# Reordering the stages of two chained attention blocks: where the weighted sum, the head picks and the projections stand

## The chip, the cores and the metric

One core of one Trainium2 chip. The time is that of the device for one execution of the whole program, in microseconds (us). The kernel before was timed in three runs; one more view of it is a profiled execution, whose trace all rows below come from.

## What is computed

The input is x of 16 x 16 tokens by 192 channels, fp32. Two residual attention blocks follow each other, each with 12 heads of 16 channels and a group norm over 32 groups in front:

```
x = x + L0(gn(x))
x = x + L1(gn(x))
L0: q,k,v = gn(x) @ w_qkv.T + b; each is convolved by a depthwise 3x3 filter and layer-normed over its
    16 channels; attn = softmax(q*scale @ k + rel_h + rel_w); o = attn @ v + q; o @ w_proj.T + b
L1: q,k,v = gn(x) @ qkv_w + b, with a rank-16 addition to q and to v;
    attn = softmax(q*scale @ k + rel_h + rel_w); o = attn @ v; o @ proj_w + b
```

rel_h and rel_w are relative-position scores: a token's q times a table row that is chosen by the distance in y or in x. So the second block can't start before the first has its sum, and within a block the attention of each group of heads needs its own scores, maxima, exponentials, weighted sum and division.

## The kernel before

Everything is kept with channels on the partitions and the 256 tokens along the free axis. Block 0 (b = 0) holds its projected channels in five tiles: A (q of heads 0 to 7), B (k of heads 0 to 7), D (the rest of q and k), C (v of heads 0 to 7) and E (v of heads 8 to 11). TensorE (PE) convolves A and C by nine matmuls each, VectorE (DVE) convolves B and a part of D, and GpSimd (POOL) does the rest of D and all of E. Each tile is then centred (`centre_tile`, L780), squared by ScalarE (ACT) (`tile_stats`, L360), averaged over its head's channels on PE (`variance`, L771), turned into a reciprocal deviation by ACT (`tile_rstd`, L365: a Ln, then an Exp) and normalised by DVE (`normalise`, L556: two operations). C and E are turned to have tokens on the partitions (`turn`, L799) and copied into `va`, C's heads by DVE (`v_to_tokens`, L679) and E's by ACT (`v_to_tokens_e`, L470).

The attention of a block works on three groups of four heads (HG = 3), a group being two pairs. On PE one group takes these steps, each a function:

- `pick_unit` (L824), n = 0 for q and 1 for k: selects a group's heads from the tiles, four matmuls of 256 columns each (high and low parts). ACT copies q out (`move_q`), DVE copies k out (`move_k`).
- `rel_units` (L839): 64 small matmuls that give the relative-position scores. ACT copies their high part (`rel_high`, L378), DVE forms the low part (`rel_low`, L569).
- `score_pair` (L861): the scores by query, for two heads, eight matmuls. DVE takes a row maximum of each head (`maximum`, L576).
- `turn_maxima` (L879): the maxima of a group onto the free axis, two matmuls; ACT copies them (`copy_maxima`, L382).
- `pair_by_key` (L891): the scores again, by key, minus the maxima, twelve matmuls for two heads. ACT takes the exponentials (`exponentials`, L388), one operation per head.
- `weigh` (L910): the exponentials times v, eight fp32 matmuls, which the trace lists as 16 records. A column of ones in `va` gives the sums with it. ACT copies the result (`o_copy`, L393).
- `spread_sums` (L923): one fp32 matmul that spreads the sums; ACT makes the reciprocal from it by a Ln and an Exp (`group_tail`, L397), DVE multiplies (`o_norm`, L583).
- `out_project` (L935), t = 0 or 1 for the two halves of the output channels: the group's output onto the accumulator `y_ps[t]`. `q_project` (L942, block 0 only) and `add_input` (L1003) add q's part and the block's input with the bias onto the same accumulators.
- For the last group `direct_sums` (L950) makes the sums by eight fp32 matmuls of its own, and DVE normalises straight from PSUM.

Every engine's order is written out by hand in a function `stage(b, s, between)` of that engine, with s = 0, 1, 2, and `last_stage(b)` behind it. Stage s handles the scores of group s and the keys of group g = s - 1; `between` holds block-specific work that is put in at numbered places. The engines meet at semaphores alone, and each takes its instructions in the written order, so a wait holds up everything behind it. PSUM has eight banks. The picks, rel and scores rotate through four of them (`ring`: banks 6, 0, 1, 4), and `ring_free` (L809) waits until the last content of a bank has been read; a pick of the next group must thus wait for the first maxima of this one. The keys use banks 2 and 3. The weighted sums and spread sums of groups 0 and 1 are in bank 5, those of group 2 in banks 1 and 0. The accumulators `y_ps` are banks 7 and 6.

PE's order in a stage before (L960): the turn of the maxima of group g, rel of s, the first key pair of g, `weigh` of g - 1, the first score pair of s, the second key pair of g, the second score pair of s, the q pick of s + 1, the spread sums of g - 1, the k pick of s + 1. The order in `last_stage` (L1018): add_input of t = 1, the turn, the first key pair, [block 0: the turn of E], weigh of group 1, [q_project(1)], the second key pair, the spread sums of group 1, [q_project(0), add_input(0)], both projections of group 0, the direct sums and weigh of group 2, both projections of group 1 and of group 2. `warm_up` (L735) issues matmuls on a tile of zeros whose result nobody reads; some stand between the steps of both blocks.

## Time and profile before

| what | value |
|---|---|
| median of three runs | 106.75 us (105.17 to 108.04) |
| the profiled execution | 105.17 us |
| its span, first to last instruction | 103.4 us |
| PE busy | 92.7 us (90%), 1017 matmul records |
| DVE busy | 58.2 us (56%) |
| ACT busy | 47.8 us (46%) |
| POOL busy | 31.4 us (30%) |
| block 0, from its first rel on, to its end | 24.1 to 62.0 us |
| block 1, from its first rel on, to its last projection | 69.4 to 100.6 us |

Times in the rows are microseconds from the start of the span. A PE row of several matmuls gives the start of the first and the time to the modelled end of the last; matmuls overlap, so a single one of 256 columns is listed with 0.28 us though the next starts 0.12 us later. An fp32 matmul is listed as two records, an fp32r or bf16 one as a single one.

### The profile page before, as it was taken

The page shows a single profiled execution, that of the slowest core. Times are in us where ns is not written, and L with a number is a line of the kernel's source. Part 1 is how long each engine was busy: PE and PEld are TensorE (multiplying, and loading weights), DVE is VectorE, ACT ScalarE, POOL GpSimd, SP SyncE. Part 2 cuts the span into 40 slices and gives each one's busy share as a digit, 9 for nine tenths or more (in the row PEclk, how much of TensorE's full clock was granted, in tenths as well). Part 3 has the DMA queues.
Part 4 walks back from the last instruction along what each step waited for, and adds up shares of the span by engine and source line. Part 5 has one row for each costly group of instructions (what it writes and reads, how often), then busy time and mean ns, then how long its engine had stood idle before and what let it go on. Part 6 is the DMA issues. An engine that isn't in the chain of part 4 may idle for free.

```text
span 103.4 us, 2471 instructions
## 1 busy us (share of the span) xinstructions
PE 92.7 (90%) x1017; PEld 65.3 (63%) x1017; DVE 58.2 (56%) x128; ACT 47.8 (46%) x109; POOL 31.4 (30%) x47
## 2 busy tenths in 40 slices
PE   4799999999869999999699999799699899869990
PEld 1145787488657868957466654696487776845540
DVE  3449489756799689555710135434695674631130
ACT  4010192772506686188566024145136467556721
POOL 7948600299999999400000000000000000000000
PEclk9999999999999999999999999999999999999999
DMA  1999200000000000000000000000000000000002
GB/s 43 325 294 317 52 0 0 0 0 6 0 3 0 10 0 0 10 0 0 0 6 0 0 0 0 0 6 0 0 6 0 0 6 0 0 0 6 0 0 76
DMA packets 2253, 3.02 MB, mean 29 GB/s; under 512 B 369, under 2 KB 1794, under 8 KB 2242
## 3 DMA queue, kind: packets, MB, share of 16 engines
q1 hardware_dynamic: 1346, 1.44, 4.9%
q10 hardware_dynamic: 752, 1.29, 4.2%
q8 instruction: 8, 0.13, 0.6%
q0 software_dynamic: 144, 0.13, 0.5%
q14 instruction: 3, 0.02, 0.1%
HBM read 2.66 MB, written 0.20 MB: 28 GB/s over the span
## 4 chain that ended last, share of the span: by engine, by line
PE 69%; DVE 18%; ACT 5%; DMA 3%; issue 2%
PE bank L754 8%; PE bank L931 8%; DVE mx L580 7%; DVE r L573 7%; PE bank L852 6%; PE bank L765 6%; PE bank L905 6%; PE bank L874 5%; PE bank L739 4%; PE bank L919 4%; PE bank L856 3%; DMA x<-x_t 3%; PE bank L835 3%; ACT r L380 3%; PE bank L778 2%; PE bank L796 2%
## 5 line engine op out<-in xcount | busy, mean ns | idle before, releaser
L580 DVE TENSOR_REDUCE mx<-bank 128x2 fp32r<-128x512 f32 x24 | 15.1, 683 | 4.1 <-PE bank L874 4.1
L390 ACT ACTIVATE pt<-bank 128x512 f32<-128x512 f32 x24 | 13.0, 594 | 7.0 <-PE bank L905 7.0
L573 DVE SCALAR_TENSOR_TENSOR r<-r,vec,bank 64x512 fp32r<-64x512 f32 x12 | 8.9, 743 | 7.1 <-ACT r L380 7.0
L739 PE MATMUL bank<-warm 128*128 128x512 bf16 x31 | 10.7, 468 | 1.3 <-POOL warm L283 1.3
L754 PE MATMUL bank<-xn,w 96*128 96x256 f32 (+1 forms) x40 | 10.1, 443 | 0.6 <-DVE xn L553 0.6
L380 ACT ACTIVATE r<-bank 64x512 fp32r<-64x512 f32 x12 | 7.1, 590 | 7.2 <-PE bank L856 7.0
L328 POOL TENSOR_SCALAR tap_p<-pad,vec 64x256 f32<-64x256 f32 (+1 forms) x11 | 10.4, 943 | 0.0
L874 PE MATMUL bank<-k,q 64*128 64x256 f32 x48 | 6.9, 307 | 2.4 <-DVE r L573 1.8
L905 PE MATMUL bank<-q,k 64*128 64x256 f32 x48 | 8.0, 313 | 1.1 <-ACT mt L386 0.9
L765 PE MATMUL bank<-pad,taps_m 128*128 128x256 f32 x36 | 8.6, 383 | 0.0
L754 PEld LDWEIGHTS bank<-xn,w 96*128 96x128 f32 (+1 forms) x40 | 6.1, 191 | 3.7 <-issue 1.3
L835 PE MATMUL bank<-hi,pick 128*128 128x256 f32 x24 | 7.5, 337 | 0.9 <-DVE mx L580 0.8
L331 POOL TENSOR_TENSOR conv_p<-conv_p,tap_p 64x256 f32<-64x256 f32 (+1 forms) x11 | 8.0, 728 | 0.9
L874 PEld LDWEIGHTS bank<-k,q 64*128 64x128 f32 x48 | 4.7, 184 | 5.4 <-DVE r L573 5.0
L587 DVE TENSOR_TENSOR on<-os_,srec 128x256 f32<-128x256 f32 x4 | 1.7, 426 | 10.8 <-ACT srec L401 10.8
L765 PEld LDWEIGHTS bank<-pad,taps_m 128*128 128x128 f32 x36 | 7.0, 197 | 1.0
L905 PE MATMUL bank<-mt,nhot_r 64*128 64x256 f32 x48 | 7.1, 278 | 0.0
L905 PE MATMUL bank<-r,hot 64*128 64x256 f32 x48 | 7.1, 277 | 0.0
L852 PE MATMUL bank<-q,rel_w 64*64 64x32 f32 x192 | 6.6, 207 | 0.0
L852 PEld LDWEIGHTS bank<-q,rel_w 64*64 64x64 f32 x192 | 6.0, 134 | 0.8 <-issue 0.3
L919 PE MATMUL bank<-pt,va 128*32 128x256 f32 x96 | 6.4, 383 | 0.0
L905 PEld LDWEIGHTS bank<-q,k 64*128 64x128 f32 x48 | 4.9, 185 | 2.3 <-ACT mt L386 1.2
(106 smaller groups left out, 175.6 us busy)
## 6 DMA issues: line engine op xcount, KB each, us to landing
wp<-w_proj ACTq DMA_DIRECT2D x1, 576.0 KB, 7.7
w<-w_qkv SPq DMA_DIRECT2D x1, 432.0 KB, 7.9
w<-w_qkv SPq DMA_DIRECT2D x1, 288.0 KB, 4.6
cst<-consts ACTq DMA_DIRECT2D x1, 256.0 KB, 4.8
x<-x_t SPq DMA_DIRECT2D x1, 192.0 KB, 3.3
wpq<-w_proj_q ACTq DMA_DIRECT2D x1, 192.0 KB, 8.0
out_t<-x SPq DMA_DIRECT2D x2, 96.0 KB, 1.8
w<-w_qkv SPq DMA_DIRECT2D x1, 144.0 KB, 5.2
```

The costliest lines, as they stand in the source:

```text
L328: pool.tensor_scalar(tap.rearrange("p (a c) -> p a c", a=SIDE), src, w, None, ALU.mult).then_inc(p_tap, 1)
L390: act.activation(pt[:, h, :, :], key_banks[h % 2][:, :].rearrange("p (k n) -> p k n", k=QT), ACT.Exp).then_inc(exped[b], 1)
L573: dve.scalar_tensor_tensor(out=dst, in0=dst.bitcast(F32), scalar=vec[PARITY[r], MASK:MASK + 1], in1=unit_rel_src(g, r), op0=ALU.mult, op1= ...
L580: dve.tensor_reduce(mx[:, h // 4, :, 64 * (h % 2) + h % 4 // 2], ring_bank(h // 4, 4 + h % 4)[:, :].rearrange("p (q n) -> p q n", q=QT), A ...
L739: pe.matmul(to[:, :], warm[:, 0:128], warm[:, :], start=True, stop=True)
L754: mm = pe.matmul((qkv_ps if b == 0 else qkv1_ps)[i][p:p + width, :], w[:, k, col:col + width], xn[:, k, :], start=(k == 0), stop=(k == 1))
L765: mm = pe.matmul(cen_ps[t][0:r, :], taps_m[:, v, k, 0:r], pad[:, t, k // 3:k // 3 + SIDE, k % 3:k % 3 + SIDE], start=(k == 0), stop=(k == ...
L835: pe.matmul(dst, pick[:, v, i:i + 2, :], hi[:, place3[t], :], start=True, stop=False)
L852: pe.matmul(out[r][0:64, y], rel_w[rows, 2 * b, SIDE - 1 - y, 0:64], heads[r][:, y], start=True, stop=False, skip_group_check=True)
L874: mm = pe.matmul(ring_bank(g, 4 + 2 * j + r)[:, q * TOK:(q + 1) * TOK], (q2, r2)[part][rows, pair, cols], hot2[rows, :] if part else k2[ro ...
L905: mm = pe.matmul(key_banks[r][:, k * TOK:(k + 1) * TOK], weights, moving, start=(part == 0), stop=(part == 2))
L919: mm = pe.matmul(o_ps[g][32 * j:32 * j + 32, :], va[:, k, 4 * g + j, :], pt[:, 4 * g + j, k, :], start=(k == 0), stop=(k == QT - 1), skip_ ...
```

## The change

The change moves steps within the hand-written orders of PE, ACT and DVE. It adds no computation and removes none.

- PE, `stage`: both picks of group s stand at the start of stage s (for all s), and no longer at the end of stage s - 1. `spread_sums` of g - 1 stands behind them, ahead of the turn of the maxima. `weigh` of group g is the last step of stage g + 1, behind the second score pair; it was in the next stage, between the first key pair and the first score pair. In stage 2 the projection of group 0 onto y 0 stands ahead of it.
- PE, `last_stage`: the projection of group 0 onto y 1, the turn, the spread sums of group 1, the first key pair, [q_project(1)], the second key pair, both projections of group 1, the direct sums and weigh of group 2, both projections of group 2.
- PE, block 0: `variance(C)` and `centre_tile(D)` and one warm-up stand ahead of the q pick of group 1. The second lora product moves to stage 2 ahead of the turn of the maxima; `centre_tile(E)` is followed by `q_project(0)`, `variance(E)` by `add_input(0, 0)`, and `turn(E)` stands in stage 2 ahead of the second score pair. E is centred in bank 5 and no longer in bank 7, and waits for the first sums' Ln (`s_logged`) in place of `w1_set`, which stands in `q_and_e` now. `weigh` of groups 1 and 2 in block 0 waits for both copies into `va`; the same wait is gone from `q_project(0)` and `add_input(0, 0)`.
- PE, block 1: the warm-ups stand in other places, eight before and after.
- ACT: the copy of a group's weighted sum is the last step of its stage; Ln and Exp of group g - 1's sums stand behind `move_q` in the stage, in the last stage those of group 1 between the two pairs of exponentials. E's statistics, deviation and copy to `va` each stand one place earlier in stage 2 or move into it.
- DVE: the first group's `o_norm` is in stage 2, ahead of the maxima; E is normalised there too, ahead of the maxima.

```diff
--- before.py
+++ after.py
@@ -162,9 +162,9 @@
 
         qkv_ps = [bank[i][:, 0:TOK] for i in range(5)]
         qkv1_ps = [bank[i][:, 0:TOK] for i in (0, 3, 5)]
-        cen_ps = {t: bank[i][:, 0:TOK] for t, i in ((A, 0), (B, 5), (C, 2), (D, 7), (E, 7))}
-        var_ps = {t: bank[i][:, 0:TOK] for t, i in ((A, 1), (B, 1), (C, 3), (D, 3), (E, 7))}
-        turn_ps, group_ps, v_ps = {C: bank[5], E: bank[7]}, bank[4][0:HALF], bank[7]
+        cen_ps = {t: bank[i][:, 0:TOK] for t, i in ((A, 0), (B, 5), (C, 2), (D, 7), (E, 5))}
+        var_ps = {t: bank[i][:, 0:TOK] for t, i in ((A, 1), (B, 1), (C, 3), (D, 3), (E, 5))}
+        turn_ps, group_ps, v_ps = bank[5], bank[4][0:HALF], bank[7]
 
         ident = cst[:, ID0:ID0 + 128]
         centre = cst[:, CEN0:CEN0 + 128]
@@ -404,6 +404,8 @@
 
                 g = s - 1
                 move_q(b, s)
+                if g >= 1:
+                    group_tail(b, g - 1)
                 if 0 in between:
                     between[0]()
                 if g >= 0:
@@ -415,8 +417,6 @@
                 if g >= 0:
                     exponentials(b, 4 * g)
                     exponentials(b, 4 * g + 1)
-                if g >= 1:
-                    o_copy(b, g - 1)
                 if 2 in between:
                     between[2]()
                 if g >= 0:
@@ -424,18 +424,16 @@
                     exponentials(b, 4 * g + 3)
                 if 3 in between:
                     between[3]()
+                if g >= 0:
+                    o_copy(b, g)
 
             def last_stage(b):
                 copy_maxima(b, HG - 1)
-                group_tail(b, HG - 3)
                 exponentials(b, 4 * (HG - 1))
                 exponentials(b, 4 * (HG - 1) + 1)
-                o_copy(b, HG - 2)
-                if b == 0:
-                    v_to_tokens_e()
+                group_tail(b, HG - 2)
                 exponentials(b, 4 * (HG - 1) + 2)
                 exponentials(b, 4 * (HG - 1) + 3)
-                group_tail(b, HG - 2)
                 group_tail(b, HG - 1)
 
             def copy_lora():
@@ -471,7 +469,7 @@
                 act.wait_ge(v_turned, 2)
                 act.wait_ge(ones_set, 1)
                 act.activation(va[:, :, 8:12, 0:HD],
-                               turn_ps[E][:, 0:QT * HD * 4].rearrange("p (q h c) -> p q h c", q=QT, c=HD), ACT.Copy).then_inc(v_set[0], 1)
+                               turn_ps[:, 0:QT * HD * 4].rearrange("p (q h c) -> p q h c", q=QT, c=HD), ACT.Copy).then_inc(v_set[0], 1)
 
 
             group_rstd(0)
@@ -490,7 +488,7 @@
             tile_rstd(B)
             stage(0, 0, {0: lambda: high(B), 1: lambda: tile_stats(C), 2: lambda: tile_rstd(C), 3: lambda: tile_stats(D)})
             stage(0, 1, {0: lambda: tile_rstd(D), 1: lambda: high(D)})
-            stage(0, 2, {2: stats_e, 3: lambda: tile_rstd(E)})
+            stage(0, 2, {1: stats_e, 2: lambda: tile_rstd(E), 3: v_to_tokens_e})
             last_stage(0)
 
 
@@ -601,6 +599,8 @@
                 rel_low(b, s, 1)
                 if late_k(b, s):
                     move_k(b, s)
+                if s >= 2:
+                    o_norm(b, s - 2)
                 if 2 in between:
                     between[2]()
                 maximum(b, 4 * s)
@@ -681,7 +681,7 @@
                 dve.wait_ge(ones_set, 1)
                 dve.wait_ge(v_turned, 1)
                 dve.tensor_copy(va[:, :, 0:8, 0:HD],
-                                turn_ps[C][:, 0:QT * HD * 8].rearrange("p (q h c) -> p q h c", q=QT, c=HD)).then_inc(v_set[0], 1)
+                                turn_ps[:, 0:QT * HD * 8].rearrange("p (q h c) -> p q h c", q=QT, c=HD)).then_inc(v_set[0], 1)
 
             def low_d_and_v():
                 low(D)
@@ -691,9 +691,7 @@
             stage(0, 0, {0: k_in, 2: lambda: taps(D, 2, 4), 3: lambda: taps(D, 4, D_SPLIT)})
             normalise(C)
             stage(0, 1, {1: lambda: normalise(D), 2: low_d_and_v})
-            stage(0, 2, {1: lambda: add_lora(1)})
-            normalise(E)
-            o_norm(0, HG - 3)
+            stage(0, 2, {1: lambda: add_lora(1), 2: lambda: normalise(E)})
             o_norm(0, HG - 2)
             o_norm(0, HG - 1)
 
@@ -722,7 +720,6 @@
             low1(D)
             stage(1, 1, {1: v_in})
             stage(1, 2)
-            o_norm(1, HG - 3)
             o_norm(1, HG - 2)
             o_norm(1, HG - 1)
 
@@ -790,7 +787,7 @@
                     parts = [conv[:, 1, :], conv_p[:, 0, :]]
                 else:
                     pe.wait_ge(p_sum, 2 * TAPS - D_SPLIT)
-                    pe.wait_ge(w1_set, 2)
+                    pe.wait_ge(s_logged[0], 1)
                     parts = [conv_p[0:64, 1, :]]
                 for n, part in enumerate(parts):
                     mm = pe.matmul(cen_ps[t][0:r], centre[0:r, 0:r], part, start=(n == 0), stop=(n == len(parts) - 1))
@@ -802,7 +799,7 @@
                 if t == C:
                     pe.wait_ge(full_set, n_cen[B])
                 for q in range(QT):
-                    mm = pe.transpose(turn_ps[t][:, q * r:(q + 1) * r], full[0:r, t, q * 128:(q + 1) * 128],
+                    mm = pe.transpose(turn_ps[:, q * r:(q + 1) * r], full[0:r, t, q * 128:(q + 1) * 128],
                                       ident[0:r, 0:r])
                 mm.then_inc(v_turned, 1)
 
@@ -909,7 +906,7 @@
 
             def weigh(b, g):
                 pe.wait_ge(exped[b], 4 * g + 4)
-                pe.wait_ge(v_set[b], 1 if b == 0 and g < HG - 1 else 2)
+                pe.wait_ge(v_set[b], 1 if b == 0 and g == 0 else 2)
                 if b == 1 and g == 0:
                     pe.wait_ge(lo_set[1], 3)
                 if g == 1:
@@ -942,8 +939,6 @@
             def q_project(t):
 
                 pe.wait_ge(d_wpq, 16)
-                if t == 0:
-                    pe.wait_ge(v_set[0], 2)
                 for k, (tile, r) in enumerate(((A, 128), (D, 64))):
                     onto_y(0, t, wpq[0:r, k, t * HALF:(t + 1) * HALF], full[0:r, tile, :])
 
@@ -960,12 +955,13 @@
             def stage(b, s, between={}):
 
                 g = s - 1
-                if s == 0:
-                    pick_unit(b, s, 0)
+                pick_unit(b, s, 0)
                 if 0 in between:
                     between[0]()
-                if s == 0 and not late_k(b, s):
+                if not late_k(b, s):
                     pick_unit(b, s, 1)
+                if g >= 1:
+                    spread_sums(b, g - 1)
                 if 1 in between:
                     between[1]()
                 if g >= 0:
@@ -979,8 +975,6 @@
                     pair_by_key(b, g, 0)
                 if 3 in between:
                     between[3]()
-                if g >= 1:
-                    weigh(b, g - 1)
                 if 4 in between:
                     between[4]()
                 score_pair(b, s, 0)
@@ -989,16 +983,10 @@
                 if 5 in between:
                     between[5]()
                 score_pair(b, s, 1)
-                if s < HG - 1:
-                    pick_unit(b, s + 1, 0)
-                if 6 in between:
-                    between[6]()
                 if g >= 1:
-                    spread_sums(b, g - 1)
-                if s < HG - 1:
-                    pick_unit(b, s + 1, 1)
-                if 7 in between:
-                    between[7]()
+                    out_project(b, g - 1, 0)
+                if g >= 0:
+                    weigh(b, g)
 
             def add_input(b, t):
 
@@ -1006,8 +994,6 @@
                     pe.wait_ge(add_set, 1)
                     pe.wait_ge(d_bias, 16)
                     pe.wait_ge(x_ones, 2)
-                    if t == 0:
-                        pe.wait_ge(v_set[0], 2)
                 else:
                     pe.wait_ge(x_set, 2)
                     pe.wait_ge(v_set[1], 2)
@@ -1018,24 +1004,17 @@
             def last_stage(b):
                 g = HG - 1
                 add_input(b, 1)
+                out_project(b, 0, 1)
                 turn_maxima(b, g)
+                spread_sums(b, g - 1)
                 pair_by_key(b, g, 0)
-                if b == 0:
-                    turn(E)
-                weigh(b, g - 1)
                 if b == 0:
                     q_project(1)
                 pair_by_key(b, g, 1)
-                spread_sums(b, g - 1)
-                if b == 0:
-                    q_project(0)
-                    add_input(0, 0)
-                out_project(b, 0, 0)
-                out_project(b, 0, 1)
+                out_project(b, 1, 0)
+                out_project(b, 1, 1)
                 direct_sums(b, g)
                 weigh(b, g)
-                out_project(b, 1, 0)
-                out_project(b, 1, 1)
                 out_project(b, 2, 0)
                 out_project(b, 2, 1)
 
@@ -1077,17 +1056,21 @@
             variance(B)
             convolve(C, 1, 0, 2)
 
-            def c_and_d():
-                variance(C)
-                centre_tile(D)
-
-            def d_variance():
-                variance(D)
-                warm_up(1, bank[5])
-
-            stage(0, 0, {0: lambda: convolve(C, 1, 2, 5), 4: lambda: convolve(C, 1, 5, TAPS), 6: c_and_d, 7: lambda: warm_up(1, bank[5])})
-            stage(0, 1, {1: d_variance, 3: lambda: turn(C), 4: lambda: lora_second(0), 6: lambda: lora_second(1)})
-            stage(0, 2, {2: lambda: centre_tile(E), 5: lambda: variance(E)})
+            def q_and_e():
+                pe.wait_ge(w1_set, 2)
+                centre_tile(E)
+                q_project(0)
+
+            def x_and_e():
+                variance(E)
+                add_input(0, 0)
+
+            stage(0, 0, {0: lambda: convolve(C, 1, 2, 5), 4: lambda: convolve(C, 1, 5, TAPS)})
+            variance(C)
+            centre_tile(D)
+            warm_up(1, bank[5])
+            stage(0, 1, {0: lambda: variance(D), 1: lambda: warm_up(1, bank[5]), 3: lambda: turn(C), 4: lambda: lora_second(0)})
+            stage(0, 2, {1: lambda: lora_second(1), 2: q_and_e, 3: x_and_e, 5: lambda: turn(E)})
             last_stage(0)
 
 
@@ -1110,8 +1093,8 @@
                     mm.then_inc(v_proj, 1)
 
             project_v(0)
-            stage(1, 0, {0: lambda: project_v(1), 4: project_rest, 6: lambda: warm_up(2, bank[2]), 7: lambda: warm_up(2, bank[2])})
-            stage(1, 1, {3: lambda: add_input(1, 0), 4: lambda: warm_up(2, bank[5])})
+            stage(1, 0, {0: lambda: project_v(1), 4: project_rest, 5: lambda: warm_up(1, bank[2])})
+            stage(1, 1, {0: lambda: warm_up(2, bank[2]), 1: lambda: warm_up(3, bank[2]), 3: lambda: add_input(1, 0)})
             stage(1, 2)
             last_stage(1)
```

## Rows read from the trace of the kernel before

**Rows 1.** The page's slices: granted TensorE clock in tenths of full speed.
```profile
PEclk9999999999999999999999999999999999999999
```

**Rows 2.** Busy time in stretches: start:end, length, each engine's busy us, granted clock.
```profile
26.40:62.04 35.64, 33.40 (x398) 24.09 (x397) 21.58 (x38) 18.78 (x42) 15.51 (x21) 1.00 0.01 2
...
69.41:100.65 31.24, 28.20 (x434) 20.52 (x434) 16.50 (x28) 15.64 (x32) 0.00 (x0) 1.00 0.01 2
```

**Rows 3.** The chain of waits, block 1: start, us, engine, line.
```profile
76.93 1.03 PE bank L852 x32
...
84.36 1.03 PE bank L852 x32
...
85.40 0.56 PE bank L856 x32
...
88.14 0.79 PE bank L874 x8
...
88.92 2.49 DVE mx L580 x4
...
91.46 0.35 PE bank L887 x2
```

**Rows 4.** Timeline of PE, block 1: start, us, line, operation [idle before].
```profile
82.56 0.39 PE L835 MATMUL bank<-hi,pick 128*128 128x256 f32 x1
...
83.50 0.28 PE L836 MATMUL bank<-lo,pick 128*128 128x256 f32 x1
...
86.62 1.07 PE L919 MATMUL bank<-pt,va 128*32 128x256 f32 x16
...
89.99 0.70 PE L925 MATMUL bank<-os_,cst 128*128 128x256 f32 x2
...
90.52 0.60 PE L931 MATMUL bank<-x,add_w 97*96 97x256 f32 x2
```

**Rows 5.** Timeline of ACT, block 1.
```profile
89.63 1.08 ACT L390 ACTIVATE pt<-bank 128x512 f32<-128x512 f32 x2 [1.09 <-PE bank L905]
...
92.11 0.37 ACT L399 ACTIVATE slog<-bank 128x256 f32<-128x256 f32 x1
```

**Rows 6.** Timeline of PE, the end of block 1.
```profile
94.41 0.38 PE L905 MATMUL bank<-q,k 64*128 64x256 f32 x2 [0.17 <-ACT pt L390]
...
96.81 1.07 PE L956 MATMUL bank<-pt,ones 128*32 128x256 f32 x16
...
97.69 1.05 PE L919 MATMUL bank<-pt,va 128*32 128x256 f32 x16
...
98.67 1.97 PE L931 MATMUL bank<-on,wp 128*96 128x256 f32 x8
```

**Rows 7.** Timeline of block 0: PE, then one row of ACT and one of DVE.
```profile
30.54 0.38 PE L835 MATMUL bank<-hi,pick 128*128 128x256 f32 x1 [0.53 <-DVE mx L580]
...
34.21 1.10 PE L852 MATMUL bank<-q,rel_w 64*64 64x32 f32 x32
...
36.92 0.89 PE L1058 MATMUL bank<-lo_w,lo_t 16*96 16x192 f32 x4
...
42.24 1.10 PE L852 MATMUL bank<-q,rel_w 64*64 64x32 f32 x32
...
50.34 0.34 PE L887 MATMUL bank<-ident_r,mx 128*66 128x128 f32 x2 [0.32 <-DVE mx L580]
...
55.61 1.19 PE L931 MATMUL bank<-full,wpq 128*96 128x256 f32 x4
...
48.73 0.46 ACT L368 ACTIVATE lnl<-bank,vec 64x256 f32<-64x256 f32 x1
...
50.32 0.42 DVE L559 TENSOR_TENSOR nrm<-cen_e,rstd 64x256 f32<-64x256 f32 x1
```

**Rows 8.** Timeline of PE: warm-up matmuls at the start and between the blocks.
```profile
1.30 3.17 PE L739 MATMUL bank<-warm 128*128 128x512 bf16 x7 [1.30 <-POOL warm L283]
...
61.87 1.24 PE L739 MATMUL bank<-warm 128*128 128x512 bf16 x5
```

## The prediction

> **What bounds the kernel now.** I read the stretches first. In block 0 from its first relative-position product on, PE is busy 33.40 of 35.64 us; in block 1 it is 28.20 of 31.24 [rows 2], at the full granted clock throughout [rows 1]. So PE is nearly full, yet the chain of waits doesn't run along PE alone. In block 1 a stage repeats: 64 small matmuls for the relative positions (rel), ACT's copies and DVE's subtractions of their result, the first score pair 3.78 us after rel's start (84.36 to 88.14), four row maxima of DVE for 2.49 us, then the turn of the maxima (L887) at 91.46 [rows 3]. One stage is 84.36 - 76.93 = 7.43 us. Everything else of PE lies in the two shadows of that chain: both picks run at 82.56 to 83.8, under the maxima, and weigh at 86.62 to 87.7, under the ACT and DVE work on rel; so does the spread of the sums at 89.99 under the next maxima [rows 4]. The turn comes at once when the last maximum is out, and rel right behind it. That order is the thing to look at, because PE takes its groups as they are written.
>
> **Prices.** A pick is four records 0.12 apart, 0.47 us (eight of them lie between 82.56 and 83.78); a group's first record is 0.11 longer than a following one (0.39 against 0.28), which I take as the cost of changing between the fp32r groups and the fp32 ones [rows 4]. rel is 1.60 (84.36 to 85.96) [rows 3]. By the same 0.12 a score pair is 0.47, a key pair 0.71, the turn 0.24. weigh is 1.00, the spread 0.53 (89.99 to 90.52) [rows 4]. An output projection is 0.43 of useful PE time, for eight records take 1.97 with a wait among them; the direct sums are 0.88 (96.81 to 97.69) [rows 6]. add_input goes by the same two-pass record count as the spread, 0.53. q_project is 1.1, lora_second 0.82 net of its last record's tail [rows 7]. Two exponentials end at 89.63 + 1.08 = 90.71, 2.57 us after the score pair started [rows 3, 5].
>
> **The change, block 1** (times of the execution before, its own frame). The warm-ups are the same eight in number, but three instead of two stand last before the turn: rel of stage 1 starts at 76.93 + 0.23 = 77.16. Score pair: + 3.78 = 80.94. The last two exponentials: + 2.57 = 83.51. Here the change adds a wait: weigh(0) now stands last in the stage and waits for these exponentials, with both picks, the spread, the turn and rel of the next stage queued behind it, and ACT and DVE waiting for those. weigh ends at 84.53, the picks at 85.58 (0.11 + 0.94), the spread at 86.22 (0.11 + 0.53; ACT's output copy, some 0.4 us, is over by then under the picks), the turn at 86.57. So rel of stage 2 starts 2.21 us later than 84.36. The maxima end 3.27 us after the score pair, at 84.21, and hide only the first 0.7 us of this. What goes away, weigh between the key pair and the score pair, cost nothing where it was: it ended at 87.7, and the score pair started at 88.14 when DVE was done [rows 3, 4]. DVE's new place for the first normalisation is free too: the operation of 0.4 us fits ahead of the first maximum, which waits for the score pair. ACT's Ln of the first sums (0.37) and the Exp of the same size behind it, 0.82 us with the hand-over [rows 5], fit ahead of rel's end.
>
> Stage 2: score pair at 90.35, exponentials over at 92.92; one projection is under them. weigh(1) ends at 93.94, add_input at 94.47, a projection at 94.90, and the turn starts at 95.01 against 91.46: + 3.55. The maxima are over at 93.62 and no longer decide.
>
> The tail gives some back. Before, turn to second key pair took 94.41 - 91.46 = 2.95 us [rows 3, 6]. Now the spread of group 1 stands between turn and key pair, 0.64 us under ACT's copy of the maxima, which hides all but 0.2: second key pair at 95.01 + 3.15 = 98.16. weigh(1) is no longer here, but before it only filled PE's wait for the exponentials (0.17 idle was left) [rows 6]. ACT now does Ln and Exp of group 1 (0.82) between the exponential pairs; norm of 0.42 by DVE, then the two projections of group 1, 0.97, end at 100.37, just behind the last exponentials. Direct sums and weigh run to 100.37 + 0.88 + 1.05 = 102.30, norm to 102.86, the last two projections to 103.85. Before they ended at 98.67 + 1.97 = 100.64 with four projections behind weigh [rows 6]; the two that moved ahead save 0.35 net over the tail. Block 1: **+3.2**.
>
> **Block 0.** PE has more of its own here. The pick at 30.54 lay in a wait for DVE's taps (0.53 idle before it) [rows 7]; now variance C is done early, the centring of D still waits for the same taps, and the pick follows: + 0.58, rel at 34.79. Score pair 38.6, exponentials 41.2, weigh 42.2, picks 43.25, spread 43.9, lora_second 44.7, turn 45.05: rel of stage 2 at 45.05 against 42.24, + 2.8 [rows 7]. Behind rel (1.6): centring E 0.57, q_project 1.1, key pair 0.82, variance E 0.55, add_input 0.53, score pair at 50.3. q_project and add_input are moved up from the tail, no work added. Then a second new wait: turn(E) stands ahead of the second score pair and needs E normalised, that is the exponentials 4 and 5 (over at 50.25), ACT's two operations from 0.46 us each and DVE's two of 0.42 [rows 7]: 52.05, while PE was through at 51.6. The four maxima are queued behind that normalisation on DVE. Second score pair to 52.85, projection 53.4, weigh 54.4, add_input and projection 55.35, turn at 55.45 against 50.34: + 5.1. From there before it took 62.04 - 50.34 = 11.7. Now weigh(1), q_project(0), add_input(0) and two projections are out of it; by the prices above turn and spread end at 56.35, key pair 57.15, q_project 58.35, key pair 59.15, the norm of group 1 is there at 59.7, its projections 60.65, direct sums 61.55, weigh 62.6, norm 63.15, projections 64.15. Block 0: **+2.1**.
>
> The cross-check is PE's idle time: no matmul is added or dropped in the whole kernel, so block 0 can lose only by new idle and more changes of kind. It had 35.64 - 33.40 = 2.24 idle [rows 2]; new are about 0.6 (taps D), 0.8 (exponentials ahead of weigh(0)), 0.45 (turn E), 0.5 (norm of group 1).
>
> **Sum.** 2.1 + 3.2 = +5.3 us. The profiled execution took 105.17 us (span 103.40 and 1.77 around it), which is the lowest of three runs; on it the sum makes 110.5, on the median of 106.75 it makes 112.0. Three runs spread over 2.7% don't say which is nearer, so I take the middle, 111.3. **Bounds of the terms:** if the changes of kind cost nothing (about twelve places on the path of 0.11) and the new waits of block 0 are absorbed, the sum is 5.3 - 1.3 - 1.5 = 2.5. If every new switch costs double and block 0's waits add instead of overlapping, it is 5.3 + 1.3 + 1.2 = 7.8. The operations themselves all stand in the trace; what it doesn't show is weigh running beside the maxima, and I bound that by nothing and by 0.5 us a place.
>
> **Rivals.** *PE's total decides.* The work on PE is unchanged, block 0 is 94% busy [rows 2], so the waits only change places and the time stays within 2%: 106.8, up to 108.8 if part of block 1's loss remains. For it: block 0's fill. Against: in block 1 the turn and rel follow the last maximum directly [rows 3], and each 1 us put ahead of them is 1 us of the stage. The Trainium skill states a rule that says this, in Trace analysis, section "Identifying Performance Opportunities": improvement generally means improving the most-contended engine. By that rule alone this change would move nothing, 106.8.
>
> *Faster.* The mechanism is weigh under the maxima: its place is the end of each stage. For that weigh, picks and spread, 1.0 + 1.05 + 0.64 = 2.7 us, would have to fit between the last exponentials and the last maximum. Then block 0's idle of 2.24 is filled and block 1 keeps the tail's 0.35: 106.75 - 2.6 = 104.2. It decides from 2.7 us of room; by the steps above there is 84.21 - 83.51 = 0.7, so it is 2.0 short.
>
> *The clock falls.* The longest idle of PE in the new order is 90.35 less the end of the key pair at 88.9, 1.45 us in stage 2, where weigh stood. Before, weigh's end at 87.69 left 0.45 there [rows 3, 4], at full clock [rows 1]. Warm-ups at the start were 0.45 us apart, seven in 3.17, and five took 1.24 between the blocks [rows 8]: half speed doubles PE's share. A stage holds some 6.7 us of PE work (28.20 / 31.24 of 7.43 [rows 2]); half of it at half speed costs 3.3 more, 114.6, and all of it 118.0. The Trainium skill names such a mechanism in TensorE: Matmul & The Clock Gate, section "A second HAM failure mode: psum-queue depth-cycling": short idles between matmul groups can make the clock swing.
>
> That the change doesn't do what it says I leave out: each engine's order is the written one.
>
> **Chances.** Forecast, both blocks lose: 0.75, own range 108.9 to 114. Clock falls too: 0.05. Within 2%: 0.11. Faster: 0.09. A measurement of this kernel can tell about 2% from no change, so slower 0.80, same 0.11, faster 0.09. The range leaves out the faster case, most of the unchanged one and the far end of the clock: 107.5 to 115.0; its low end is the sum's low bound of 2.5 on the lowest run, its high end 7.8 on the median with a little over.
>
> **What would show it.** Right: in block 1, L919 ahead of the picks with PE waiting for ACT L390 before it; rel of stage 2 about 9.4 us after rel of stage 1 (7.43 before); the turn of the last stage 8.4 us after it (7.1 before); L559 for E ending later than the first score pair of stage 2; PE's busy time unchanged to 1 us and its idle up by some 5. Wrong: weigh starting before the maxima are half through, rel at the old distance, or the tail behind the last turn shorter by over 2 us in block 1.

## The result and the profile after

The kernel after takes 111.28 us in the median of four runs (110.63 to 113.84), the kernel before 105.96 in the median of four (104.98 to 108.04); the ratio is 1.057, with a 95% interval of 1.048 to 1.066. It is slower. A kernel's executions fall into a faster and a slower group, and a ratio in this document compares only the fast ones of both kernels, so it is not the quotient of the medians. The profiled execution took 111.16 us, with a span of 109.4.

The page of the kernel after, parts 1 and 2 (compare [rows 1]):

```profile
PE 94.7 (87%) x1017; PEld 65.6 (60%) x1017; DVE 58.1 (53%) x128; ACT 48.3 (44%) x109; POOL 31.5 (29%) x47
...
PEclk9999999999999999999999999999999999999999
```

PE has as many records as before and is busy for 2 us more in a span that is 6 us longer; the granted clock is full here too. Where the 6.0 us lie, two stretches tell: S0, from block 0's first score pair to the end of its last projection, and S1, from block 1's first rel to the end of its last projection. Busy time in these stretches, kernel after (start:end, length, busy PE, PEld, DVE, ACT, POOL, granted clock; compare [rows 2]):

```profile
29.94:65.08 35.14, 32.04 (x389) 22.45 (x390) 19.09 (x35) 18.10 (x40) 13.33 (x19) 1.00 0.01 2
72.45:106.64 34.19, 28.44 (x435) 20.37 (x434) 16.59 (x28) 15.81 (x32) 0.00 (x0) 1.00 0.01 1
```

and the kernel before:

```profile
28.79:62.04 33.25, 31.65 (x389) 22.87 (x390) 19.30 (x35) 17.81 (x40) 13.20 (x19) 1.00 0.01 2
69.41:100.65 31.24, 28.20 (x434) 20.52 (x434) 16.50 (x28) 15.64 (x32) 0.00 (x0) 1.00 0.01 2
```

S0 grew by 1.89 us, of which 1.50 are PE's idle time (3.10 against 1.60); S1 grew by 2.95, of which 2.71 are idle (5.75 against 3.04). Together 4.84. The other 1.15 us of the span are gone before S0 begins, in code that the change leaves alone; the section on the hardware shows it.

The chain of waits of the kernel after in block 1 (start, us, engine, line; compare [rows 3]):

```profile
80.33 1.04 PE bank L849 x32
...
85.61 1.08 ACT pt L390 x2
...
86.74 1.07 PE bank L916 x16
87.81 0.31 PE bank L832
...
88.97 0.43 PE bank L922 x2
89.40 0.12 PE bank L884 x2
89.52 1.03 PE bank L849 x32
...
93.30 0.74 PE bank L871 x8
```

From one rel to the next it is 89.52 - 80.33 = 9.19 us, 7.43 before. DVE's maxima have left the chain. In their place stand the exponentials of ACT, then weigh (L916), the picks (L832, L833), the spread (L922) and the turn (L884), all in a row ahead of rel. From rel to the score pair it is 3.78 as before.

The timeline of PE, kernel after, block 1 (compare [rows 4] and [rows 6]; idle before in brackets):

```profile
86.74 1.07 PE L916 MATMUL bank<-pt,va 128*32 128x256 f32 x16 [0.70 <-ACT pt L390]
...
93.30 0.39 PE L871 MATMUL bank<-k,q 64*128 64x256 f32 x2 [1.43 <-DVE r L571]
...
100.75 0.39 PE L902 MATMUL bank<-q,k 64*128 64x256 f32 x2 [1.17 <-ACT pt L390]
...
101.94 1.10 PE L928 MATMUL bank<-on,wp 128*96 128x256 f32 x4 [0.21 <-DVE on L585]
...
105.52 1.10 PE L928 MATMUL bank<-on,wp 128*96 128x256 f32 x4 [0.62 <-DVE on L585]
```

These are the new idle times: 0.70 ahead of weigh, 1.43 where weigh used to run behind rel (0.44 was left there before), 1.17 in the last stage where weigh of group 1 used to run (0.17 before), and 0.21 and 0.62 where the last projections wait for DVE's norms (none before). The waits for DVE's maxima and ACT's copy ahead of and behind the turns (0.25, 0.34 and 0.47 before) are gone. The same in block 0 (compare [rows 7]):

```profile
32.79 0.70 PE L793 MATMUL bank<-conv,cst 128*128 128x256 f32 x2 [1.01 <-DVE conv L650]
...
42.32 1.07 PE L916 MATMUL bank<-pt,va 128*32 128x256 f32 x16 [0.71 <-ACT pt L390]
...
45.99 1.10 PE L849 MATMUL bank<-q,rel_w 64*64 64x32 f32 x32
...
52.96 0.27 PE L802 MATMUL bank<-cst,full 64*128 64x64 f32 x1 [0.30 <-DVE full L559]
```

### The profile page after: what moved, and what is told of

Read it like the earlier page. It is cut to its first block, busy times and chain, and to the rows that moved or that the text cites. A ratio compares the mean times of both kernels' runs of the same rounds, so it can differ in the third digit from the quotient of the medians.

```text
span 109.4 us, 2469 instructions
## 1 busy us (share of the span) xinstructions
PE 94.7 (87%) x1017; PEld 65.6 (60%) x1017; DVE 58.1 (53%) x128; ACT 48.3 (44%) x109; POOL 31.5 (29%) x47
## 4 chain that ended last, share of the span: by engine, by line
PE 67%; DVE 14%; ACT 11%; DMA 3%; issue 2%; DVEq 0%
PE bank L751 8%; PE bank L928 7%; PE bank L762 7%; DVE r L571 7%; ACT pt L390 6%; PE bank L849 6%; PE bank L916 6%; PE bank L902 5%; PE bank L736 4%; PE bank L871 4%; PE bank L832 3%; PE bank L853 3%; DMA x<-x_t 3%; ACT r L380 3%; PE bank L833 2%; PE bank L793 2%
## 5 line engine op out<-in xcount | busy, mean ns | idle before, releaser
L762 PE MATMUL bank<-pad,taps_m 128*128 128x256 f32 x36 | 9.9, 428 | 0.0
L762 PEld LDWEIGHTS bank<-pad,taps_m 128*128 128x128 f32 x36 | 7.9, 223 | 1.4
L928 PE MATMUL bank<-on,wp 128*96 128x256 f32 x24 | 7.0, 398 | 1.7 <-DVE on L585 1.7
L916 PE MATMUL bank<-pt,va 128*32 128x256 f32 x96 | 6.4, 383 | 1.5 <-ACT pt L390 1.4
L832 PE MATMUL bank<-hi,pick 128*128 128x256 f32 x24 | 7.5, 338 | 0.0
L565 DVE CAST k<-bank 128x512 fp32r<-128x512 f32 x6 | 4.1, 690 | 5.1 <-PE bank L833 5.0
```

What stands on the lines that cost most here:

```text
L762: mm = pe.matmul(cen_ps[t][0:r, :], taps_m[:, v, k, 0:r], pad[:, t, k // 3:k // 3 + SIDE, k % 3:k % 3 + SIDE], start=(k == 0), stop=(k == ...
L832: pe.matmul(dst, pick[:, v, i:i + 2, :], hi[:, place3[t], :], start=True, stop=False)
L916: mm = pe.matmul(o_ps[g][32 * j:32 * j + 32, :], va[:, k, 4 * g + j, :], pt[:, 4 * g + j, k, :], start=(k == 0), stop=(k == QT - 1), skip_ ...
L928: mm = pe.matmul(y_ps[t], weights, moving, start=first_y[b][t], stop=stop, skip_group_check=True)
```

## The experiments

Single times scatter by some 5% from execution to execution (102.93 to 108.35 us for the kernel before), so the traces' stretches S0 and S1 decide here and the times only stand beside them. S1 is read below from rel's start on the timeline, by which it is 31.30 before and 34.24 after.

**One block at a time.** The kernel after with block 1's orders put back (`stage1` and `last_stage1` are the functions of before, on PE, ACT and DVE; the diff shows PE's calls):

```diff
-            stage(1, 0, {0: lambda: project_v(1), 4: project_rest, 5: lambda: warm_up(1, bank[2])})
+            stage1(1, 0, {0: lambda: project_v(1), 4: project_rest, 6: lambda: warm_up(2, bank[2]), 7: lambda: warm_up(2, bank[2])})
...
-            last_stage(1)
+            last_stage1(1)
```

> The kernel after with block 1's orders (PE, ACT, DVE) put back to those of before; block 0 stays new. Two stretches are read: S0, from block 0's first score pair to the end of its last projection (33.25 us before, 35.14 after), and S1, from block 1's first rel to the end of its last projection (31.24 before, 34.19 after). My theory, that each block pays by its own waits: S0 35.1, S1 31.2, ratio to before about 1.02. Rival A, that PE's fill absorbs block 0's loss and all comes from block 1: ratio 1.00, S0 about 33.3. Rival B, that the loss of the profiled execution is partly in the start (the first convolution ended 1.15 us later there, in code that the change doesn't touch) and belongs to the change: the first score pair starts at 29.9 again, not at 28.8.

Measured: S0 35.09, S1 31.30, the median 108.32 us against 105.0 for the kernel before beside it, ratio 1.010 (0.990 to 1.030), which can't tell 1.00 from 1.02. Rel to rel in block 1 is back at 7.43, in the timeline of PE of this kernel:

```profile
80.04 1.10 PE L911 MATMUL bank<-q,rel_w 64*64 64x32 f32 x32
...
87.20 0.34 PE L946 MATMUL bank<-ident_r,mx 128*66 128x128 f32 x2 [0.25 <-DVE mx L616]
87.47 1.10 PE L911 MATMUL bank<-q,rel_w 64*64 64x32 f32 x32
```

The turn waits for DVE's maximum again, and rel follows at once. Block 0 keeps its loss, so rival A is out: PE's fill does not absorb it. The first score pair still starts at 30.13, but rival B is out all the same: other kernels with the new order in block 0 start it at 28.54 and 28.69 (the tail's order put back, the turn of E late), as early as the kernel before (28.79 and 28.63). The other way round, the kernel before with block 1's orders made new (`stage1` and `last_stage1` are those of after):

```diff
-            stage(1, 1, {3: lambda: add_input(1, 0), 4: lambda: warm_up(2, bank[5])})
+            stage1(1, 1, {0: lambda: warm_up(2, bank[2]), 1: lambda: warm_up(3, bank[2]), 3: lambda: add_input(1, 0)})
...
```

> The kernel before with block 1's orders alone made those of after. My theory: S0 33.25, S1 34.2, ratio to before about 1.028. Rival A (only block 1 pays): ratio 1.05. If the two blocks' costs depend on each other, the two ratios of this run and the one with block 1 put back don't multiply to the whole change's 1.057.

Measured: rel to rel in block 1 is 9.18, as after. The sizes of S0 and S1 can't be read, for the granted clock fell in block 0 and again behind rel of stage 2. S0 is 34.81 with an order that takes 33.25 elsewhere, and S1 is 35.52. From the page and the timeline of PE of this kernel:

```profile
PEclk9999999999999999589999999999999998599999
```

```profile
91.92 0.58 PE L934 MATMUL bank<-k,q 64*128 64x256 f32 x2 [1.43 <-DVE r L609]
```

The second fall comes at the end of the new idle time: the granted clock is 1.00 up to 91.5 us, 0.90 from there to 92.0 and 0.50 on to 95.0. That is where the rival of the falling clock had it, and S1 is 1.28 us longer than the 34.24 of the same order at full clock. The median is 111.25 against 105.0 for the kernel before beside it, 6.25 us more, where the traces size block 1's part at 2.95. Whether the two costs multiply is not shown by this.

**Which of the moved steps costs.** The kernel after with both picks ahead of weigh:

```diff
-                pick_unit(b, s, 0)
+                if s == 0:
+                    pick_unit(b, s, 0)
...
                 if g >= 1:
                     out_project(b, g - 1, 0)
+                if s < HG - 1:
+                    pick_unit(b, s + 1, 0)
+                    pick_unit(b, s + 1, 1)
                 if g >= 0:
                     weigh(b, g)
```

> The kernel after with both picks of the next group put back ahead of the weighed sum, where they wait for nothing but the first maxima. My theory, that what costs is the work between the exponentials and the next rel: in block 1 the weighed sum of stage 1 starts 0.1 to 0.2 later, its idle wait of 0.70 is filled by the picks, and rel of stage 2 comes 8.4 us after rel of stage 1 (9.19 after, 7.43 before); S1 33.4, S0 33.5 to 34.2 (the picks of group 1 fill the wait for D's taps, 1.01 idle), ratio about 1.035. Rival: the weighed sum under the maxima costs all of it (PE contention with DVE's reads, or the wait for the exponentials alone): rel to rel stays above 9, ratio 1.055.

Measured: rel to rel 9.16, S1 34.22, median 111.27 us (before beside it 105.0), ratio 1.066 (1.052 to 1.081). My expectation missed, and the rival's wording did not fit either. The picks did fill the wait ahead of weigh, which started 6.84 us after rel (6.48 after), 0.36 later and not 0.1 to 0.2; but two things that the picks had covered appeared behind it. In block 0 the forecast gain failed too: with the clock at 1.00, from the first score pair to rel of stage 2 it is 16.30 us, 16.05 after. S0 as a whole is 39.39, with the clock at about half from 48 to 60 us. Timeline of this kernel, PE and ACT:

```profile
90.56 1.07 PE L916 MATMUL bank<-pt,va 128*32 128x256 f32 x16
...
91.70 0.38 ACT L395 ACTIVATE os_<-bank 128x256 f32<-128x256 f32 x1 [1.56 <-PE bank L916]
91.98 0.59 ACT L375 ACTIVATE q<-bank 128x512 fp32r<-128x512 f32 x1
92.13 0.70 PE L922 MATMUL bank<-os_,cst 128*128 128x256 f32 x2 [0.50 <-ACT os_ L395]
92.48 0.47 PE L884 MATMUL bank<-ident_r,mx 128*66 128x128 f32 x2
...
92.88 1.10 PE L849 MATMUL bank<-q,rel_w 64*64 64x32 f32 x32
```

The spread stands idle 0.50 for ACT's copy of weigh's result, and that copy is also ahead of ACT's copy of q (L375), though q was picked by 90.2 already. So rel comes no earlier. Next, the spread of block 1 behind rel as well:

```diff
-                if g >= 1:
+                if g >= 1 and b == 0:
                     spread_sums(b, g - 1)
...
                 rel_units(b, s)
+                if g >= 1 and b == 1:
+                    spread_sums(b, g - 1)
...
-                if g >= 1:
+                if g >= 1 and b == 0:
                     group_tail(b, g - 1)
...
                 rel_high(b, s, 1)
+                if g >= 1 and b == 1:
+                    group_tail(b, g - 1)
```

> As the run with the picks back, and in block 1 the spread of the sums of group 0 is put behind rel, with ACT's Ln and Exp behind its copies of rel. My theory: another 0.5 us off rel to rel in block 1 (7.9), S1 32.9, ratio about 1.03; what is left of rel to rel over 7.43 is the weighed sum alone. Rival: ACT's Ln and Exp ahead of the exponentials delay these by 0.8 and the gain is lost at the stage's end, S1 33.4 or more.

Measured: rel to rel 8.90, not 7.9; median 112.07 us, ratio 1.073 (1.058 to 1.088). The timeline of PE of this kernel says at rel what is left:

```profile
92.26 0.93 PE L851 MATMUL bank<-q,rel_w 64*64 64x32 f32 x26 [0.72 <-ACT q L375]
```

S1 is 34.97, but the granted clock fell to 0.50 in it, between 95 and 98.5 us, so this trace doesn't decide the rival about its end. Then ACT's order alone was changed on top:

```diff
                 move_q(b, s)
+                if g >= 1:
+                    o_copy(b, g - 1)
...
                 if 3 in between:
                     between[3]()
-                if g >= 0:
-                    o_copy(b, g)
```

(the last stage begins with the copy of group 1 likewise)

> As the run with picks and spread back, and ACT copies q of the next stage before it copies the weighed sum. In that run rel of stage 2 stood 0.72 us idle for ACT's copy of q, which was queued behind the copy of the weighed sum. If ACT's order is what took the picks' gain, rel to rel in block 1 falls from 8.90 to 8.1 (weighed sum over at +7.8, turn 0.3), leaving 0.7 over the 7.43 of before for the weighed sum. If it isn't, it stays at 8.9.

Measured: rel to rel 8.11, where 8.1 was forecast; S1 33.57; median 111.64 us against 106.63, ratio 1.074 (1.069 to 1.079). The times don't show the gain: the kernel after, timed beside it, has 1.058. Timeline of this kernel, ACT and PE:

```profile
87.03 0.60 ACT L375 ACTIVATE q<-bank 128x512 fp32r<-128x512 f32 x1
...
87.40 1.07 PE L919 MATMUL bank<-pt,va 128*32 128x256 f32 x16
...
88.40 0.34 PE L887 MATMUL bank<-ident_r,mx 128*66 128x128 f32 x2
88.54 0.38 ACT L395 ACTIVATE os_<-bank 128x256 f32<-128x256 f32 x1 [0.91 <-PE bank L919]
88.67 1.11 PE L852 MATMUL bank<-q,rel_w 64*64 64x32 f32 x32
```

Now q is copied while PE weighs, the turn follows weigh, and rel follows the turn. DVE's last maximum is out 7.11 us after rel, as before (7.12), and the turn comes 7.84 after rel instead of 7.16. The 1.76 us of a stage of block 1 (9.19 - 7.43) are thus split: 0.68 by weigh itself beside the maxima (8.11 - 7.43), and 1.08 by the picks and the spread behind it, which come free only together, and only when ACT copies q first. Block 0 of this kernel has the picks ahead and ACT's q first but the spread still ahead of the turn, and nothing came free there: rel of stage 1 to rel of stage 2 is 10.31, 10.13 after. Of the 1.08 in block 1 only 0.67 reach its end (S1 34.24 to 33.57): from rel of stage 2 to the last turn it is 8.64 instead of 8.22, at full clock. ACT's Ln and Exp now stand ahead of the exponentials, and PE's second key pair waits 0.16 for these. That is the loss at the stage's end which the rival of the run before named (S1 33.4 or more), though it takes only a part of the gain.

**Block 0's second wait.** The turn of E behind the second score pair, and E's normalisation between the maxima:

```diff
-            stage(0, 2, {1: lambda: add_lora(1), 2: lambda: normalise(E)})
+            stage(0, 2, {1: lambda: add_lora(1), 3: lambda: normalise(E)})
...
                 score_pair(b, s, 1)
+                if 6 in between:
+                    between[6]()
...
-            stage(0, 2, {1: lambda: lora_second(1), 2: q_and_e, 3: x_and_e, 5: lambda: turn(E)})
+            stage(0, 2, {1: lambda: lora_second(1), 2: q_and_e, 3: x_and_e, 6: lambda: turn(E)})
```

> The kernel after with the turn of E behind the second score pair of stage 2 and DVE's normalisation of E between the second and third maximum. My theory: PE no longer waits 0.3 us before the second score pair, the turn of E waits instead until 52.3 + 0.4 in the after's frame, and block 0 gains 0.3 us at most (rel of stage 2 to the last turn 10.1 after, 9.8 to 10.1 here; S0 34.8 to 35.1). Rival, that the maxima held up behind DVE's normalisation set the stage's end: the gain is 0.8 or more. Slices with a granted clock under 1.00 are left out of the reading.

Measured: nothing that tells the two apart. The granted clock was at 0.50 through most of this stage, and rel to the last turn is 14.2 us. Median 113.35 us against 106.67. The trace of the kernel after answers the rival instead: the four maxima are over at 52.83 + 2.47 = 55.30, PE has no idle time from the turn of E (52.96) to the last turn at 56.12, and so the maxima don't set the stage's end. This wait costs its 0.30 us of idle at most. The rest of block 0's loss is read from its trace, and no run takes it apart.

**The tail.** The order of before for the last stage's end:

```diff
                 exponentials(b, 4 * (HG - 1) + 1)
-                group_tail(b, HG - 2)
                 exponentials(b, 4 * (HG - 1) + 2)
                 exponentials(b, 4 * (HG - 1) + 3)
+                group_tail(b, HG - 2)
...
-                out_project(b, 1, 0)
-                out_project(b, 1, 1)
                 direct_sums(b, g)
                 weigh(b, g)
+                out_project(b, 1, 0)
+                out_project(b, 1, 1)
```

> The kernel after with the tail's order put back: ACT's Ln and Exp of group 1 behind the last exponentials, both projections of group 1 behind weigh of group 2. My theory: the direct sums start 0.6 to 1.0 earlier, the projections fill PE's wait of 0.62 for DVE's norm, and of the 0.9 moved behind some 0.3 to 0.4 stays: S1 34.0 to 34.3 (34.24 after), so this part of the change is worth nothing either way within 0.3. Rival, that the new tail order is what gave back 0.57 us of block 1's loss: S1 34.8.

Measured: in block 0, with the clock at 1.00, from the last turn to the end of the projections 67.80 - 58.73 = 9.07 us, 8.96 after (65.08 - 56.12). Undoing this part costs 0.11: it is nearly neutral, as my theory had it. In block 1 the granted clock fell to 0.50 at 105.0 us, again inside an idle time of PE (1.17 us, from 104.45 to 105.62), so S1 (35.70) says nothing of the order. Median 113.07 us against 106.67.

**The clock.** Both kernels once more on one chip.

> The kernel before, unchanged, for its trace and times beside the next one. Each theory of the reordering expects S0 33.25, S1 31.2 and rel to rel 7.43 in block 1 wherever the granted clock is 1.00, and a ratio of 1. What is open is how much the first 30 us and the granted clock vary from execution to execution: if the clock falls for some slices here too, with the old order, then the falls aren't made by the change's idle times alone.

Measured: median 106.5 us, ratio 0.999 (0.991 to 1.008). S1 is 31.30. S0 is 36.31 instead of 33.25, with the order of before, and the stretches of this trace show why (columns as above, the granted clock is the number behind POOL's):

```profile
41.00:42.00 1.00, 1.00 (x9) 0.75 (x7) 0.49 (x1) 0.19 (x1) 0.95 (x3) 1.00 0.00 0
42.00:43.00 1.00, 1.00 (x35) 0.93 (x33) 0.92 (x2) 0.38 (x1) 0.50 (x2) 1.00 0.07 16
43.00:44.00 1.00, 1.00 (x41) 0.88 (x38) 0.23 (x1) 0.25 (x1) 0.00 (x0) 0.84 0.03 8
44.00:50.00 6.00, 6.00 (x48) 3.83 (x46) 2.10 (x4) 2.93 (x7) 0.00 (x0) 0.50 0.00 0
```

This fall is of another kind than the one in block 1 above: PE was busy without a gap when the clock went to its 1.2 GHz level, and the small matmuls of rel were running. A weigh took 1.93 us in it instead of 1.07.

> The kernel after, unchanged, on the same chip. My theory: S0 35.1, S1 34.2 where the clock stays 1.00, so 4.85 us over before, ratio 1.046 if the starts are alike. The clock rival: the idle of 1.43 in stage 2 of block 1 makes the clock fall in the slices behind it, S1 goes over 35.5, and the mean granted clock of the timed runs is lower than that of the kernel before.

Measured: median 112.89 us against 106.63, ratio 1.058 (1.049 to 1.067). S1 is 34.24, the same as in the first trace of it: the idle of 1.43 us did not make the clock fall in this execution. S0 is 37.73, and here too the clock fell in block 0, between 48 and 55 us. In the series up to this one, 29 timed runs of the kernel before have a mean of 105.64 us at a mean granted clock of 0.983, 11 of the kernel after 111.76 at 0.974. What is missing to 1.00, times the span, is the most that it can cost: 0.017 x 104 = 1.8 us and 0.026 x 110 = 2.9. So of the 6.1 us between the means the clock can have brought 1.1, and 5.0 are left for the order, where the traces show 4.84.

Five warm-up matmuls in the longest new idle time:

```diff
+            def fill():
+                pe.wait_ge(moved_k[1], 3)
+                warm_up(5, bank[0])
+
-            stage(1, 2)
+            stage(1, 2, {3: fill})
```

> The kernel after with five warm-up matmuls (1.1 us) in the longest new idle time, 1.43 us between the key pair and the score pair of stage 2 in block 1. My theory: they cost nothing and gain nothing in S1 (34.2 where the clock is 1.00). The clock rival: filling the idle keeps the granted clock up, the mean clock of the timed runs rises from 0.974 to before's 0.983 and the times fall by 1 us. The trace of the kernel before taken again speaks against it: there the clock fell to 0.50 at 43.8 us behind 4 us in which PE was never idle for more than 0.03 us.

Measured: S1 34.23, median 112.1 us against 106.67, mean granted clock of six runs 0.974. They neither cost nor bring anything, and the mean clock is that of the kernel after (0.974). A cost that falls on one execution in several, as in the kernel before with block 1's order made new, would not show in six runs.

**A version on the side of the kernel before.** Its last stage has gaps of 0.32 and 0.47 us around the turn in block 0. Both blocks' gaps filled (`q_project(t, which)` issues only the named one of its two matmuls; the last lines are ACT's order):

```diff
                 add_input(b, 1)
+                if b == 0:
+                    q_project(1, (0,))
                 turn_maxima(b, g)
+                if b == 0:
+                    q_project(1, (1,))
+                else:
+                    out_project(b, 0, 0)
                 pair_by_key(b, g, 0)
...
-                    q_project(1)
...
-                out_project(b, 0, 0)
+                    out_project(b, 0, 0)
...
+                if b == 1:
+                    group_tail(b, HG - 3)
                 copy_maxima(b, HG - 1)
-                group_tail(b, HG - 3)
+                if b == 0:
+                    group_tail(b, HG - 3)
```

> The kernel before, with PE's gaps in the last stage filled: in block 0 the two matmuls of q_project(1) stand to the left and right of the turn of the maxima (0.32 and 0.47 idle there), in block 1 one projection of group 0 stands behind that turn, with ACT's Ln and Exp of group 0 ahead of its copy of the maxima. Theory that the last stage is bound by PE's total: from the last turn to the end 0.5 to 0.8 us less in block 0 and 0.3 less in block 1, ratio 0.99. Rival, that the tail is a chain through ACT's exponentials: nothing in block 0, ratio 1.00, and later exponentials in block 1 make it longer by up to 0.4.

Measured: median 105.34 us against 106.63. From the last turn to the end it is 10.83 us in block 0 (11.70 before) and 9.36 in block 1 (9.18 before). Each forecast holds in one block: filling the gaps pays in block 0, as it must if PE's total bounds that tail, and makes block 1's tail longer, as it must if that one runs through ACT's exponentials. So block 0's part alone, against the kernel before:

```diff
                 add_input(b, 1)
+                if b == 0:
+                    q_project(1, (0,))
                 turn_maxima(b, g)
+                if b == 0:
+                    q_project(1, (1,))
                 pair_by_key(b, g, 0)
...
                 weigh(b, g - 1)
-                if b == 0:
-                    q_project(1)
```

> The kernel before with block 0's part of the gap filling alone: the two matmuls of q_project(1) left and right of the last turn of the maxima. In the run with both blocks' parts the last turn to the end took 10.83 us in block 0 (11.70 before) and 9.36 in block 1 (9.18 before). If the parts add, this kernel has 10.8 and 9.2 and beats the kernel before by 0.85 us (ratio 0.992) and that one by 0.15; if block 0's figure came from a fallen clock somewhere ahead of the turn, it stays at 11.7.

Measured: 10.81 and 9.19. The row of the first of these stretches, by the windows of this kernel, and the timeline of PE in it:

```profile
53.09:63.90 10.81, 10.76 (x99) 6.69 (x100) 2.48 (x6) 5.29 (x13) 0.00 (x0) 1.00 0.01 2
```

```profile
52.62 0.60 PE L931 MATMUL bank<-full,wpq 128*96 128x256 f32 x2
53.09 0.34 PE L887 MATMUL bank<-ident_r,mx 128*66 128x128 f32 x2
53.36 0.67 PE L931 MATMUL bank<-full,wpq 64*96 64x256 f32 x2
53.90 0.39 PE L905 MATMUL bank<-q,k 64*128 64x256 f32 x2
```

No gap is left around the turn (L887) and the clock is full. Rel to the last turn doesn't grow: 11.13 against 11.15 in the second trace of the kernel before, with a like fall of the clock in both; S0 is 35.41 against 36.31. The median is 105.27 us against 106.67 beside it. The 0.9 us are shown by the traces; in the times they are smaller than the scatter.

## Why the prediction was right, and where it was not

*The forecast time* was 111.3 for a measured 111.28. That it met so closely is luck: the base lay between two, the errors in the terms partly cancel, and the measured difference of the medians (5.3) holds 0.5 us beyond the 4.84 that the reordering is worth in the traces. Starts and the clock differ by more than that from execution to execution, and I had not priced them into the likeliest case.

*Where the time went.* Each part's change by the chains of waits, in us (block 0 from its first score pair, block 1 from its first rel):

| part | block 1: forecast, measured | block 0: forecast, measured |
|---|---|---|
| up to rel of stage 1 | +0.23, +0.36 | +0.58, +0.50 |
| rel of stage 1 to rel of stage 2 | +1.98, +1.76 | +2.23, +2.10 |
| rel of stage 2 to the last turn | +1.34, +1.40 | +2.30, +2.38 |
| the last turn to the end | -0.34, -0.57 | -3.00, -3.09 |
| sum | +3.21, +2.95 | +2.11, +1.89 |

*Block 1.* The step "here the change adds a wait" is shown by the chain above and by the run with block 1 put back. Up to rel of stage 2 four terms were off and cancel but for 0.09: weigh ended 0.24 later than forecast and the picks took 0.11 more, the spread took 0.21 less and the turn 0.23 less, for in these chains a turn takes 0.35 behind a wait and 0.12 behind other work. The tail gave back more than forecast, 0.57: the turn was again 0.23 shorter, and the spread, sized 0.2, delayed nothing, for from the end of the last turn to the second key pair it is 2.61 us in both kernels. The direct sums with weigh were right (1.94, forecast 1.93); the last norm and projections took 1.73 where I had 1.55.

*Block 0.* The wait for D's taps is 1.01, 0.48 more than the idle that stood at that place before (forecast about 0.6), the one for the exponentials 0.71 (0.8), the one for the turn of E 0.30 (0.45), the one for the norm of group 1 0.21 (0.5). The list left out 0.62 for the last norm, and the idle around the last turn that the change took away, 0.32 and 0.47. So the cross-check came near (1.50 more idle in S0) with a term missing on either side.

*The price of a change of kind.* I took the 0.11 us of a group's first record for a change between fp32r and fp32. The pick at 82.56 in [rows 4] has it behind a score pair, and both of them are fp32r in the kernel. So that is not what costs it; what does isn't shown.

*"Gives some back".* Right, but not because of the order of the tail's end, which is worth 0.1 in block 0. What is left as the reason is that weigh of group 1 and the projections of group 0 are done ahead of it; no run puts these alone back.

*The steps queued behind weigh.* I had added picks and spread one by one, as if each could be taken out for its own price. The experiments say otherwise: taking out the picks alone gave 0.03, the spread with them 0.29, and only with ACT's copy of q ahead of its copy of weigh's result 1.08. The sum came out right because in the kernel after all of them are there and cover ACT. My condition for the faster rival, 2.7 us of room under the maxima, left this second chain out.

*The rival by PE's total.* With PE's work unchanged this rival had the time unchanged. PE's busy time over S0 and S1 rose by only 0.63 us and the time by 4.84. In block 0's last stage of the kernel before, though, filled gaps on PE were worth their length, so it holds for that stretch. The Trainium skill, Perfetto Trace Analysis, section "Identifying Performance Opportunities", says that improving a kernel generally means improving its most-contended engine. PE is the busiest engine here (90%), and yet the order alone moved the time.

*The clock rival.* I tied it to the new idle of 1.45 (measured 1.43) and gave it 0.05. Most of the falls are not its doing: the clock falls in both kernels in block 0, with PE busy, and this scatter of several us should have stood in every case. But it isn't refuted for block 1. Of the six traces in which this idle stands unfilled, one (block 1's order made new) has the clock fall at its end, for 1.28 us in S1 and not 3.3; one more (the tail put back) has it fall inside a later idle. None of the five traces with block 1's old order has a fall in block 1, three of the nine with a new one do. Whether the idle brings it about is open. The Trainium skill, TensorE: Matmul & The Clock Gate, section "A second HAM failure mode: psum-queue depth-cycling", tells of a kernel whose short idles between matmul groups made the clock swing. The two falls in block 1 with PE idle could be of that kind; the one in block 0 of the kernel before, taken again, is not, for PE was busy for 3.00 of the 3.00 us from 40.0 to 43.0 us and the fall came within the next one.

## What to carry to other kernels

In a hand-ordered engine, ask of each step what shadow it stands in, and compare when its input is ready with when the chain's next step could start: weigh was ready 0.7 us before the last maximum, so moving it there, ahead of two picks that had no such wait, put the rest of it and the picks on the chain. When a step is moved to where another engine must answer it (ACT's copy), look at that engine's order too; undoing one part alone may show nothing. Where executions scatter by several per cent, compare stretches of traces at an equal granted clock, not times.

## What the runs showed of the hardware

The granted clock fell to 0.50 in block 0 in ten of the twelve traces of the experiments, with block 0 in the old order and in the new one, and in neither of the two first traces. It can cost S0 some 4 us: 39.39 with the picks back, 35.34 with ACT's q first, where PE's order in block 0 is the same and the clock stayed at 1.00. The two experiments without a fall, block 1 put back and ACT's q first, are the two whose first convolution took longest (5.52 and 5.69 us); whether one has to do with the other is open, for the first trace of before has a short one (4.22) and no fall. In block 1 the clock fell in three traces, all with a new order there; in two of these PE was idle when it fell.

The first convolution, the same 18 records in every kernel, took 4.22 us in the first trace of before and 5.55 in that of after (timeline of PE, kernel after):

```profile
12.47 5.55 PE L762 MATMUL bank<-pad,taps_m 128*128 128x256 f32 x18
```

Over all traces it took 4.2 to 5.7 us, and the first score pair started between 28.5 and 30.1 us. The records say 1.00 for the granted clock in these slices, though warm-up matmuls there were 0.45 us apart [rows 8] and two of them took 0.45 together in block 1 (chain of the kernel before, 75.44). In the convolution of the kernel after, PE ran 2 or 3 records in each half microsecond up to 15.5 us and 4 from there on; in the kernel before it ran 4 from 13.0 us on. So the speed of PE changes somewhere in the first 13 to 16 us, at another time in each execution, without a sign of it in the clock's row, and the 1.15 us between the first two traces are of this kind: the convolution starts 0.19 earlier in the second and takes 1.33 longer.
